# Second layer of two MLP levels as fp32 products instead of three fp32r products each

## What was changed

The second layer of levels 0 and 1 is computed with one fp32 product per chunk, weight `cw2` as it was loaded by `d_G`. The rounded gelu on ACT, the difference on DVE and its semaphore `c3_lo` go away, PE waits for each chunk's gelu instead, and POOL splits only the weights of the first layers (1536 columns instead of 2560). The third level is as it was. The space of `Gr` stays reserved.

```diff
-        Gr = kdr(2, 2, HC * SEQ)
-        CW_AT, CW_N = EARLY_AT["cw1"][0], LEVELS * 512 + (LEVELS - 1) * 512
+        kdr(4 * HC * SEQ)
+        CW_AT, CW_N = EARLY_AT["cw1"][0], LEVELS * 512
         CWr = kdr(2, CW_N)
...
-            def c3_low(b, lev, k):
-                for c in range(HC):
-                    dve.wait_ge(S["c3_g"], 12 * b + 8 * lev + 4 * k + c + 1)
-                    dve.tensor_tensor(Gr[:, k, 1, SEQ * c:SEQ * (c + 1)], d_G[:, k, SEQ * c:SEQ * (c + 1)],
-                                      Gr[:, k, 0, SEQ * c:SEQ * (c + 1)].bitcast(F32), ALU.subtract).then_inc(S["c3_lo"], 1)
-
...
                 for lev in range(LEVELS - 1):
-                    c3_low(b, lev, 0)
                     if routing and lev == 0:
                         half_scale(0)
-                    c3_low(b, lev, 1)
...
                     bias = we("cb1")[:, 4 * lev + c:4 * lev + c + 1]
-                    if lev < LEVELS - 1:
-                        act.activation(Gr[:, k, 0, SEQ * c:SEQ * (c + 1)], PS[:, 2 + c, :], ACT.Gelu_apprx_tanh, bias=bias)
                     act.activation(d_G[:, k, SEQ * c:SEQ * (c + 1)], PS[:, 2 + c, :], ACT.Gelu_apprx_tanh, bias=bias)\
                         .then_inc(S["c3_g"], 1)
...
             def c3_second(b, lev, k):
-                pe.wait_ge(S["c3_g"], 12 * b + 8 * lev + 4 * k + 4)
                 need(pe, S["c3_w2e"], 3 * b + 2 * lev + k - 1)
                 w2 = we("cw2")[:, 512 * lev:512 * (lev + 1)]
                 if lev < LEVELS - 1:
                     for c in range(HC):
-                        pe.wait_ge(S["c3_lo"], 8 * b + 8 * lev + 4 * k + c + 1)
-                        at = LEVELS * 512 + 512 * lev + P * c
-                        for n, (pw, px) in enumerate(PASSES):
-                            last = pe.matmul(PS[:, 6 + k, :], CWr[:, pw, at:at + P], Gr[:, k, px, SEQ * c:SEQ * (c + 1)],
-                                             start=c + n == 0, stop=c == HC - 1 and n == 2)
+                        pe.wait_ge(S["c3_g"], 12 * b + 8 * lev + 4 * k + c + 1)
+                        last = pe.matmul(PS[:, 6 + k, :], w2[:, P * c:P * (c + 1)], d_G[:, k, SEQ * c:SEQ * (c + 1)],
+                                         start=c == 0, stop=c == HC - 1)
                 else:
+                    pe.wait_ge(S["c3_g"], 12 * b + 8 * lev + 4 * k + 4)
```

More of the change, by code:

```diff
@@ L68 @@
 c1_x1 c1_hn c1_tr c1_hT c1_mm c1_tok c1_q c1_qT c1_m c1_M c1_kv c1_in c1_qm c1_red c1_yin c1_y c1_ty c1_yT c1_wo c1_xp
-w_split c3_xc c3_xn c3_xa c3_xb c3_tr c3_hT c3_h c3_uhi c3_w1 c3_g c3_lo c3_w2 c3_w2e
+w_split c3_xc c3_xn c3_xa c3_xb c3_tr c3_hT c3_h c3_uhi c3_w1 c3_g c3_w2 c3_w2e
 k_sw p_set z_fill
```

## The program it belongs to

```python
x = x + _linear_attn_with_memory(layernorm(x, ln1_g, ln1_b), wq, wk, wv, wo)
h = layernorm(x, ln2_g, ln2_b)
for l in range(LEVELS):          # LEVELS = 3, cms_w1[l]: 128 x 512, cms_w2[l]: 512 x 128
    h = jax.nn.gelu(h @ cms_w1[l] + cms_b1[l]) @ cms_w2[l] + cms_b2[l]
return x + h
```

## Where the time went without the edit

| | |
|---|---|
| median of 3 runs | 1023.79 us (1022.3 to 1024.16) |
| span of the profiled execution, first to last instruction | 1104.5 us |
| PE busy (products) | 811.1 us, 73% |
| DVE busy | 656.7 us, 59% |
| ACT busy | 600.4 us, 54% |
| POOL busy | 489.7 us, 44% |
| mean granted clock of PE | 0.874 |

### Profiler output for the unedited kernel

How to read it: one execution, slowest core, us unless ns; L and a number is a source line. 1 busy time by engine, 2 the same in 40 slices (tenths; PEclk the granted TensorE clock), 3 DMA queues, 4 the chain that set the end, 5 groups by cost and what they waited for, 6 DMA issues and landing times.

```text
span 1104.5 us, 13334 instructions
## 1 busy us (share of the span) xinstructions
PE 811.1 (73%) x3968; PEld 567.7 (51%) x3968; DVE 656.7 (59%) x1567; ACT 600.4 (54%) x1064; POOL 489.7 (44%) x436
## 2 busy tenths in 40 slices
PE   7799996778887688979954676735574748775577
PEld 4588884444544466758743454524443524443245
DVE  6532336388778585474804686736564747674556
ACT  5644445444542266576721388725675757675652
POOL 1411112356447734053474445357536654446650
PEclk9899998899999699999975879666697878886879
DMA  9920000000000000000013235636374633533114
GB/s 352 425 34 1 0 1 1 1 0 1 1 1 1 0 1 1 1 1 1 6 53 131 74 86 178 189 104 185 134 234 141 184 119 106 177 110 100 40 57 135
DMA packets 75923, 92.92 MB, mean 84 GB/s; under 512 B 24032, under 2 KB 61920, under 8 KB 73808
## 3 DMA queue, kind: packets, MB, share of 16 engines
q1 hardware_dynamic: 65248, 65.87, 18.7%
q0 software_dynamic: 10464, 25.66, 7.3%
q10 hardware_dynamic: 144, 0.59, 0.2%
HBM read 45.95 MB, written 46.13 MB: 83 GB/s over the span
## 4 chain that ended last, share of the span: by engine, by line
PE 40%; ACT 20%; DVE 19%; issue 13%; another core or an unknown queue 6%; POOL 1%; DMA 0%; DVEq 0%; ACTq 0%; POOLq 0%
PE PS L1958 3%; PE PS L1859 3%; PE PS L1747 3%; PE PS L1941 3%; PE PS L1718 3%; DVE TEMP_R L1131 3%; PE PS L2067 3%; ACT L1565 3%; PE PS L1827 2%; PE PS L1708 2%; ACT KEEP L1522 2%; ACT TEMP_R L1521 2%; PE PS L1661 2%; PE PS L1655 2%
## 5 line engine op out<-in xcount | busy, mean ns | idle before, releaser
L757 POOL DMA_INDIRECT KEEP<-moved,small x96 | 103.8, 1082 | 117.6 <-issue 48.2
L2067 PE MATMUL PS<-TEMP,KEEP 128*128 x320 | 125.7, 537 | 23.2 <-ACT TEMP L1578 20.9
L2087 PE MATMUL PS<-KEEP,TEMP 128*64 128x128 f32 x480 | 47.9, 352 | 112.4 <-issue 53.4
L662 POOL DMA_INDIRECT slots<-KEEP,small x96 | 98.1, 1022 | 57.9 <-issue 27.1
L2087 PEld LDWEIGHTS PS<-KEEP,TEMP 128*64 128x64 f32 x480 | 35.5, 177 | 135.1 <-issue 61.2
L1578 ACT ACTIVATE TEMP<-PS 128x512 f32<-128x512 f32 (+2 forms) x92 | 51.6, 561 | 92.8 <-DVE TEMP L1197 73.1
L1197 DVE COPY TEMP<-PS 128x256 f32<-128x256 f32 (+1 forms) x92 | 44.0, 478 | 95.7 <-remote 63.8
L2067 PEld LDWEIGHTS PS<-TEMP,KEEP 128*128 128x128 f32 x320 | 70.9, 239 | 54.6 <-issue 40.9
L1941 PE MATMUL PS<-TEMP_R 128*128 128x512 f32 x288 | 77.5, 417 | 15.2 <-POOL TEMP_R L702 9.1
L1591 ACT ACTIVATE KEEP<-PS,TEMP 64x128 f32<-64x128 f32 x160 | 57.7, 361 | 54.1 <-remote 44.8
L608 POOL TENSOR_TENSOR KEEP<-KEEP 128x1024 f32<-128x1024 f32 x32 | 63.7, 2005 | 51.7 <-PE PS L1859 49.9
(11 more groups left out here) (272 smaller groups left out, 1948.7 us busy)
## 6 DMA issues: line engine op xcount, KB each, us to landing
slots<-LX SPq DMA_DIRECT2D x14, 1024.0 KB, 25.5
moved<-LX SPq DMA_DIRECT2D x20, 512.0 KB
TEMP<-slots SPq DMA_DIRECT2D x20, 512.0 KB
TEMP<-experts SPq DMA_DIRECT2D x80, 64.5 KB
TEMP<-seconds SPq DMA_DIRECT2D x1, 3072.0 KB, 10.2
TEMP<-early SPq DMA_DIRECT2D x1, 2765.0 KB, 12.0
TEMP<-experts SPq DMA_DIRECT2D x80, 32.5 KB
TEMP<-slots SPq DMA_DIRECT2D x10, 258.0 KB
```

The lines of the kernel that those rows point to most:

```text
L662: pool.indirect_dma_start(dst, bass.IndirectOffsetOnAxis(ap=pos[:, h, 2 * m + k:2 * m + k + 1], axis=0), src, None).then_inc(SC[h], 16)
L757: pool.indirect_dma_start(G[:, n % 4, k, 0:w], None, src, bass.IndirectOffsetOnAxis(ap=pos[:, h, 2 * m + k:2 * m + k + 1], axis=0))\
L2067: last = pe.matmul(o, hT[:, e % 3, P * j:P * (j + 1)], EW2[:, 384 * (j % 2):][:, bass.ds(at[j], n)], start=True, stop=True)
L2087: last = pe.matmul(PS[side:side + EHID, bank, part], W1[:, e % 4, j, 1 + EHID * a:1 + EHID * (a + 1)], xTs[:, x % 2, a, part], start=a == ...
```

## Forecast, written ahead of the run

Levels were taken as bounded by ACT, then DVE, or by ACT and PE's wait for it. Gains of 10.23 us in eight levels plus 0.7 for splitting gave 1023.79 - 10.93 = 1012.9 us, range 1007.5 to 1017.5.

## Measured

Faster: a run takes 1.0% less time than it did.

The changed kernel takes 1014.79 us, median of 4 runs (1012.14 to 1017.89); the kernel before took 1023.95 beside it (4 runs, 1022.3 to 1024.16). That is 9.2 us less by the medians, a quotient of 0.9911, where 10.9 us were forecast. The ratio on record is 0.9899, 95% interval 0.9875 to 0.9923, and takes both values in. The profiled execution took 1014.94 us with a span of 1013.1, so here the span and the time of its own execution differ by 1.8 us. In what follows, "after" is this profile.

The account below looks back on a forecast made before the run.

Parts of the forecast that it names:

- Level = 12.45 us, all PE: Third stage, first two levels: after the change an undisturbed level takes 12.45 us, PE busy throughout, nothing waits.
- The cover of 1.05 us on DVE: Within a level: DVE's second evacuation ends at T+14.2, PE wants it at T+15.25; thinnest cover, 1.05 us.
- the 0.5 us held ready in the range for a slowdown: DVE's evacuations, if slowed by GpSimd as the differences are, would cost 0.5 us in up to three levels.
- The eight levels, 10.23 us: First two levels of the four pairs, third stage: 116.02 us now, 105.79 after, 10.23 less.
- The splitting, 0.7 us: GpSimd's shorter weight splitting at the previous stage's end: 0.45 to 0.9 us won, 0.7 taken.
- Sum: Whole kernel: 10.23 + 0.7 = 10.93 us less, so 1012.9 us.
- Nothing is given back later: Rest of the program after the stage; the opposing rival: half the gain lost again there, 1018.3 us, chance 0.12.
- The profiled span: Whole profiled execution: span would go from 1104.5 to about 1093.6 us.
- A product of 1.18 us: Rival, new second layers: an fp32 product's two records run one after the other, kernel 1033.8 us, chance 0.03.
- That the slow stretches go: Rival: three half-clock stretches not in the path, 1.5 + 1.7 + 1.7 us more won, 1008 us, chance 0.07.
- The price of an fp32r product: Rival, second layers: an fp32 product costs the same as fp32r, DVE's evacuation bounds the level, 979 us, chance 0.01.

Follow-up runs that it names:

- again: The changed kernel run and profiled once more, nothing altered: 1015.17 us, ratio 0.9905.
- fill_gap: Changed kernel plus fp32r products nobody reads in PE's wait behind the turns (14 in the first pair, 7 in second and third): 1012.58 us, 0.9885.
- two_gelus: Changed kernel, but ACT makes each gelu of the first two levels twice again, the rounded one unused: 1023.47 us, 0.9987.
- differences_kept: Changed kernel, but DVE makes 64 unused differences of the same size again, ahead of its evacuations: 1025.08 us, 0.9998.
- before_fill: Kernel before the change plus unread filling products on PE behind the turns (14, 7 and 7): 1025.75 us, 1.0005.
- split_kept: Changed kernel, but GpSimd splits all 2560 weight columns as before, the second layers' parts unused: 1018.12 us, 0.9936.
- mixed: Changed kernel, but each pair's second sequence goes back to three fp32r products a chunk, and all weights are split: 1017.79 us, 0.9926.
- mixed_late: Changed kernel with second sequence in three fp32r products, unread filling products, and second-layer weights' low part made in the first pair: 1012.28 us, 0.9868.
- one_pass: Changed kernel, but second layers of levels 0 and 1 as one rounded fp32r product, low parts omitted, all columns split: 984.68 us, 0.9619.

## Review

### Why the prediction was right, and where its sizes were off

The prediction was right: 1012.9 forecast, 1014.79 measured, well inside 1007.5 to 1017.5, and faster as said. Point by point:

- **Level = 12.45 us, all PE.** Shown. The undisturbed second levels are 12.45, 12.45 and 12.44, the fourth 12.86 with the 0.4 of reading told above; PE is busy throughout. The 128 records of 592 ns overlap: eight products of two records each take 6.86 us, 12.45 less the 5.59 of the first layers. PE waits for neither ACT nor DVE, except for 0.75 us for the routing pair's first gelus where the clock is full (again, fill_gap), as worked out. two_gelus and differences_kept show that both removed works bounded levels, and not the same ones. The prediction had read the second pair's first level as ACT's work and then DVE's; by differences_kept DVE's alone makes it 15.1 us.
- **The cover of 1.05 us on DVE** held: no level of after has a wait of PE for it. Its evacuations took 0.75 each, as forecast, with GpSimd busy beside them; the 0.5 us held ready in the range for a slowdown was not needed. The Trainium skill, SBUF — State Buffer, section SBUF: two separate sides, says that a DVE operation with two SBUF inputs has to take turns with a GpSimd operation that reads SBUF. The traces agree: the differences, with two inputs in SBUF, took 1.48 us each in differences_kept (11.82 for 8) beside GpSimd and 0.70 in the next level (4.17 for 6), where it was idle; the evacuations, which read PSUM and at most one input in SBUF, took 0.75 in both. GpSimd gains as foretold: its normalisations (551, 553) take 1.04 us each in after, before mostly 1.37 to 1.51.
- **The eight levels, 10.23 us.** The mechanism held; the part of this term that was mis-sized is the clock. The forecast took the slow stretches from the earlier trace rows and kept them in place: one in the first pair, one in the sorting pair, none in the second and third. They came to 6.42 us in the profile of after (2.48, 1.91, 2.46, -0.43), 7.07 in again, and 11.35 with the waits filled. Two things were missed. First, the stretches move: 3.4 us at half clock in the second pair's first layer cost 1.6 us (7.41 in after, 5.86 in again), and the second pair was 1.67 short of its term in after and only 0.12 short in again, where it had none. Second, they now count: before_fill shows for the first pair that a slow first layer was free as long as ACT and DVE set the pace, and after the change PE has next to no slack. The prediction priced this for the stretches that it kept, in the first and the sorting pair, but not for new ones; the routing pair also lost some at its end, where the small products of line 1973 took 4.66 us (the same ones 3.64 at full clock in fill_gap).
- **The splitting, 0.7 us.** The clock again. The direct saving is 0.4 to 0.5 as computed (again against split_kept), but the wait that went away stood ahead of a slow stretch, and where the stretch was gone too the saving was 3.2 (after). By medians it was 3.0; I had weighed only double speed for the work brought forward, not that the stretch itself might not come. Two of this term's figures were wrong without harm. The products of line 1847 end at 358.90 by the row (357.99 + 0.91) and not at 358.66; by the starts of 1847 and 1859 the gain is 0.39 (1.13 us before, 0.74 in after). And 1024 columns at 2.3 ns are 2.3 us and not under 1 us; the conversion took 1.47 instead of 2.32 us, so its shortening was 0.85 only because it is faster by the column than a subtraction.
- **Sum.** The two errors have opposite signs, so part of the small miss of 1.9 us is luck: -3.8 in the levels, +2.5 at the stage start in the profile of after.
- **Nothing is given back later.** The rest from the stage end is 462.5 us in after, 461.8 in again, 462.1 in fill_gap and 462.8 in before_fill, which is the kernel before with the filler, without the surplus in its span. The stage end itself comes at 550.58 instead of 559.65, 9.07 earlier, against 9.2 in the medians. mixed and mixed_late, with 466.5 and 467.2, show that a rest 4 to 5 us longer does occur, nearly the 5.5 of that rival.
- **The profiled span**, 1104.5 to "about 1093.6", was wrong, 1013.1: the 80 us belonged to that one execution, since before_fill, the same kernel with the filler, has a span of 1022.2. That they lie behind the stage was right: from the stage end on, before took 544.9 us and before_fill 462.8. Some 29 of the 82 us lie in the sorting pair's last layer: in after the row at 550.58 has the 64 products in 7.31 us without a gap, where 36 us had gone by in the earlier trace rows.
- **The rivals.** A product of 1.18 us is refuted by 592 ns records that overlap. That the slow stretches go was given 0.07 as luck; fill_gap makes it happen in three pairs and comes out 12.8 us below the kernel before of its batch, where 15.8 (1008) would follow, since some remain: in the sorting pair and at the stage start. The price of an fp32r product was computed as 44.8 us below the kernel before (979), and one_pass, which keeps the full splitting, measured 40.7 in its batch; 984 was expected before it ran and 984.68 measured.

What stays open: what sets the place of the stretches from one execution to the next, where the larger part of split_kept's 3 us lies, and the longer rest of mixed and mixed_late. The Trainium skill, TensorE: Matmul & The Clock Gate, section What's actually happening, says that the same kernel measures different numbers of cold products from run to run; after and again agree with that (the second pair at 0.88 and at 1.00).

### What to carry to other kernels

When work is taken off two engines and PE becomes the bound of a level, cost the clock anew: stretches at half clock that were free while others set the pace now cost about half of their length each (1.6 of 3.4 us). Here they stood mostly behind PE's waits, and none came where such a wait was filled with idle products. That can pay (0.9926 to 0.9859 in mixed; in the changed kernel itself the intervals overlap), while in a kernel bound elsewhere it paid nothing (1.0005). Before splitting a value to use the fast products, count what the split costs on the other engines: three fp32r products and their preparation made a level of 13.2 to 16.6 us, the single fp32 product an undisturbed one of 12.45, and one sequence in each way one of 11.82. And when the span of a profiled execution is far from the median of the runs, profile a second execution before taking the surplus for part of the kernel.

### What was not expected of the hardware

- A wait of PE of 2.2 to 2.4 us for DVE was followed by a stretch at half clock in differences_kept both times (441.28 and 487.91). Behind the turns, with 2.27 us of wait, one followed in both pairs of after and in neither of again or before.
- 32 products of 8 columns (line 1973) ran at full speed for 3.64 us in fill_gap, and yet a slow stretch began directly behind them (0.56 in the 3.4 us from 512.48); in after one began in them, at about 513.5. In after and again it lasted 6.8 us and not 3.4.
- fp32r products that follow fp32 products are shown starting 0.4 us early, at no cost of time: 6.15 for 24 instead of 5.75, with the same total.
